# First step of a state recurrence in two halves, row tiles staggered, side products cut into pieces, tail in smaller parts

**Profiler page.** One profiled execution on the slowest core, in us unless ns is written; L12 is line 12 of the kernel. 1 busy time (PEld: TensorE's weight loads), 2 busy tenths in 40 slices (PEclk: granted clock), 3 DMA queues, 4 the chain that ended last, 5 costly groups with the idle time before them and its releaser, 6 DMA issues.

```text
span 77.4 us, 1637 instructions; the slowest of 8 cores (76.7 to 77.6 us)
## 1 busy us (share of the span) xinstructions
PE 66.9 (86%) x588; PEld 49.4 (64%) x588; DVE 55.1 (71%) x88; ACT 56.5 (73%) x122; POOL 41.5 (54%) x73
## 2 busy tenths in 40 slices
PE   3999969998999999999799999999898959798500
PEld 3998724474675478798579878897786834243300
DVE  1010894766593799999999999996999717856360
ACT  1546575489978599999999559999998414973910
POOL 5100586037994734954579999998589900010000
PEclk9999999999999999999999999999999999999985
DMA  0899999601599993000000000000000000000001
GB/s 1 199 254 197 212 176 376 256 21 30 79 306 263 321 290 147 1 0 0 8 4 0 13 0 0 0 0 0 8 0 0 0 0 0 0 0 0 0 0 68
DMA packets 3063, 6.24 MB, mean 81 GB/s; under 512 B 480, under 2 KB 1776, under 8 KB 2928
## 3 DMA queue, kind: packets, MB, share of 16 engines
q1 hardware_dynamic: 2768, 5.97, 28.0%
q10 hardware_dynamic: 288, 0.18, 0.8%
HBM read 6.01 MB, written 0.14 MB: 80 GB/s over the span
## 4 chain that ended last, share of the span: by engine, by line
PE 57%; ACT 22%; DVE 11%; issue 4%; POOL 3%; DVEq 0%; ACTq 0%; POOLq 0%
PE psum L460 18%; ACT decay L791 9%; PE psum L331 6%; PE psum L523 5%; PE psum L339 4%; POOL conv L931 3%; PE psum L348 3%; DVE h L1146 2%; PE psum L403 2%; PE psum L571 2%; DVE hmax L1209 2%; ACT L889 2%; PE psum L358 1%; PE psum L543 1%; PE psum L427 1%
## 5 line engine op out<-in xcount | busy, mean ns | idle before, releaser
L1146 DVE TENSOR_TENSOR_SCAN h<-decay,psum 128x512 f32<-128x512 f32 x31 | 35.9, 1204 | 4.1 <-PE psum L460 4.1
L969 POOL TENSOR_TENSOR hc<-h,Cb 128x256 f32<-128x256 f32 x31 | 22.4, 729 | 8.9 <-DVE h L1146 7.0
L791 ACT ACTIVATE decay<-dt,negA 128x255 f32<-128x255 f32 x64 | 27.1, 504 | 0.0
L460 PE MATMUL psum<-diag_B,uT 64*128 64x128 f32 x256 | 23.9, 292 | 1.9 <-DVE h L1146 0.4
L460 PEld LDWEIGHTS psum<-diag_B,uT 64*128 64x128 f32 x256 | 18.4, 187 | 6.5 <-issue 3.9
L523 PE MATMUL psum<-ident,hc 64*128 64x64 f32 x128 | 7.8, 229 | 0.0
L523 PEld LDWEIGHTS psum<-ident,hc 64*128 64x128 f32 x128 | 6.2, 142 | 1.3 <-issue 0.3
L1054 DVE SCALAR_TENSOR_TENSOR conv<-psum,vec,conv 128x255 f32<-128x255 f32 (+2 forms) x9 | 4.2, 481 | 2.8 <-ACT conv L695 2.6
L536 PE MATMUL psum<-ones,identb 128*128 128x512 bf16 x26 | 6.1, 379 | 0.0
L331 PE MATMUL psum<-ones 128*128 128x128 f32 x20 | 4.6, 429 | 1.2 <-DVE ones L1046 1.2
L331 PEld LDWEIGHTS psum<-ones 128*128 128x128 f32 x20 | 4.3, 331 | 1.2 <-DVE ones L1046 1.2
(11 more groups left out here) (137 smaller groups left out, 101.8 us busy)
## 6 DMA issues: line engine op xcount, KB each, us to landing
w1f<-in_w SPq DMA_DIRECT2D x2, 512.0 KB, 9.5
w2f<-in_w SPq DMA_DIRECT2D x1, 1024.0 KB, 11.9
Cb<-c_rows SPq DMA_DIRECT2D x1, 768.0 KB, 8.1
wing<-in_wing SPq DMA_DIRECT2D x1, 512.0 KB, 10.1
win<-in_win SPq DMA_DIRECT2D x3, 128.0 KB, 4.2
woutT<-in_woutT SPq DMA_DIRECT2D x1, 384.0 KB, 12.0
xT<-in_xT SPq DMA_DIRECT2D x1, 256.0 KB, 3.9
wx<-in_wx SPq DMA_DIRECT2D x1, 256.0 KB, 6.7
```

What stands on the lines that cost most here:

```text
L460: return lambda half: nc.tensor.matmul(terms[:, :, half * M + r * HALF:half * M + (r + 1) * HALF], uT[rows, c, half, :], diag_B[rows, half ...
L791: a = nc.scalar.activation(decay[:, step % DECAY_RING, j, 1:T], dt[:, c, 1:T], ACT.Exp, scale=negA[:, i:i + 1])
L969: nc.gpsimd.tensor_tensor(hc[:, step % HC_RING, :, :], h[:, step % H_RING, :, M:T], Cb[:, n:n + 2, :], ALU.mult).then_inc(hc_ready, 1)
L1146: nc.vector.tensor_tensor_scan(h[:, step % H_RING, :, :].rearrange("p j t -> p (j t)"), decay[:, step % DECAY_RING, :, :].rearrange("p j t ...
```

**Old kernel.**

| | before |
|---|---|
| time, median of 3 runs | 79.75 us (79.55 to 82.05) |
| profiled execution: its own time, span of its slowest core | 79.38 us, 77.6 us |
| PE, DVE, ACT, POOL busy | 86%, 71%, 73%, 54% of the page's span |
| granted TensorE clock, all cores | 0.983 to 1.000 |
| 19 to 62 us (first input product to last scan): VectorE idle ahead of scans | 4.1 us in 5 waits, all ended by input products of TensorE |
| first scan starts, last scan ends | 20.55 us, 61.33 us |
| one scan of 512 elements | median 1,201 ns |
| copy of B, C rows by VectorE, their store issued | 15.33 us, 15.89 us |

**Computes.**

```python
# x: (4, 256, 256); per layer: three blocks, each added to x and normalised
proj = einsum('blh,eh->bel', x, Win); hs, gate = proj[:, :512], proj[:, 512:]
hs = silu(conv1d(hs, Wconv, causal, 4 taps) + bconv)
dt_in, B, C = split(einsum('bdl,pd->blp', hs, Wx))       # 128, 16, 16
dt = softplus(Wdt @ dt_in + bdt)                         # 512 channels
h = exp(A * dt_t) * h + dt_t * B_t * hs_t                # 512 x 16 states, over the tokens
y = sum_n(h * C_t) + hs * D;  y = y * silu(gate)
x = layernorm(x + y @ Wout.T)
# attention matrix from ctx alone: softmax((ctx Wq + bq)(ctx Wk + bk)^T)
x = layernorm(x + x @ attention^T)
# feed-forward, activations rounded to 8 bits per token, weights to -1, 0, 1 by their mean |w|
h = silu(round_x(x) @ round_w(W1).T);  x = layernorm(x + round_h(h) @ round_w(W2).T)
```

**Patch.** Step 0 is written as two states of 256 elements in banks 2 and 3, each with a scan of its own. From step 1 on the upper row tiles of a step are issued together with the lower ones of the step before (this began at step 3). The prefix factor moves from the B/C rows into a second diagonal pattern, so that the rows are one copy and the first diagonals read PSUM directly; the last of the four B/C products goes behind the dt products. Two u products on GpSimd go behind four diagonal pairs. The gate product is cut from two pieces of 512 columns into four of 256, the query/key and energy products into one per slot, and most side work moves to other slots. The weight signs of W1 leave the slots and go behind the last decays, three of the four W2 scalings behind the last GpSimd state product. In the tail q is rounded, transposed and multiplied in two parts, the second half of the W2 signs goes behind the silu, and h is rounded in three parts (two on VectorE, one on ScalarE) in place of two.

```diff
-H_BLOCKS = [(0, 5), (5, 8)]
+H_PARTS = [(0, 2), (2, 5), (5, 8)]
+H_ORDER = (0, 2, 1)
+H_ON_ACT = 2
-Y_SLOTS = [7, 8, 9, 10, 11, 11, 12, 12, 16, ...
+Y_SLOTS = [9, 9, 10, 10, 11, 11, 12, 12, 16, ...
-PE_AT = {"acc": STEPS + 1, "uT1": 2, "gate": {3: 0, 4: 1}, "qk": 7, "energy": 9, "wsum1": 10, "uT2": 14,
-         "wsum2": 17, "attT": {19: 0, 20: 1}, "add_x": 22, "zT": {22: 0, 24: 1, 30: 2}, "add_z": {24: 0, 26: 1, 32: 2}, "wg": 26}
-ACT_AT = {"uT1": 3, "gate": 5, "w1_abs": 7, "qk": 8, "uT2": 15, "zT": {22: 0, 24: 1, 31: 2}, "ex": 13, "attT": 20,
-          "w2_abs": {12: 0, 16: 1}, "w1_sign": {21: 0, 26: 1}, "wg": 27}
-DVE_AT = {"g2": 6, "energy": 10, "w_mean": {11: 0, 18: 1}, "w_inverse": {12: 0, 19: 1}, "srec": 14,
-          "z": {13: 0, 20: 1, 27: 2}}
-POOL_AT = {"u3": 6, "diag_srec": 14, "G": 20, "w1_scale": {13: 0, 15: 1, 17: 2, 18: 3}, "w2_scale": {24: 0, 26: 1, 28: 2}}
-ACC_STEP = STEPS - RING
+PE_AT = {"acc": STEPS + 1, "uT1": 4, "gate": {5: 0, 6: 1, 7: 2, 8: 3}, "qk": {9: 0, 10: 1}, "energy": {12: 0, 13: 1},
+         "wsum1": 11, "uT2": 15, "wsum2": 18, "attT": {19: 0, 20: 1}, "add_x": 22, "zT": {23: 0, 24: 1, 30: 2},
+         "add_z": {25: 0, 28: 1, 32: 2}, "wg": 29}
+ACT_AT = {"uT1": 5, "gate": 9, "w1_abs": 7, "qk": 11, "uT2": 18, "zT": {24: 0, 25: 1}, "ex": 16, "attT": 21,
+          "w2_abs": {13: 0, 16: 1}}
+DVE_AT = {"g2": 10, "energy": 14, "w_mean": {12: 0, 19: 1}, "w_inverse": {13: 0, 20: 1}, "srec": 17,
+          "z": {13: 0, 21: 1, 28: 2}}
+POOL_AT = {"u12": 5, "u3": 6, "diag_srec": 18, "G": 25, "w1_scale": {14: 0, 15: 1, 17: 2, 19: 3}, "w2_scale": {22: 0}}
+ACC_STEP = STEPS - RING + 1
-FILL = {"first": 4, "acc": 10, "up": 12}
+FILL = {"first": 4, "acc": 9, "up": 11}
...
-            return banks[(step + 1) % RING]
+            return banks[(step - 1) % RING]
+        def first_inputs(j):
+            return banks[FIRST_BANK + j][:, 0:T]
...
-                if step < SINGLE:
-                    row_tile(step, 0)(0)
-                    row_tile(step, 0)(1).then_inc(upper_ready, 1)
+                if step == 0:
+                    first_row_tile(0, 0)(0)
+                    first_row_tile(0, 0)(1).then_inc(upper_ready, 1)
+                    pe.wait_ge(upper_ready, 1)
+                    first_row_tile(1, 0)(0)
+                    first_row_tile(0, 1)(0)
+                    first_row_tile(1, 0)(1).then_inc(upper_ready, 1)
+                    first_row_tile(0, 1)(1).then_inc(input_ready, 1)
+                elif step == 1:
+                    pe.wait_ge(upper_ready, 2)
+                    row_tile(1, 0)(0)
+                    first_row_tile(1, 1)(0)
+                    row_tile(1, 0)(1).then_inc(upper_ready, 1)
+                    first_row_tile(1, 1)(1).then_inc(input_ready, 1)
+                elif step < STEPS:
                     pe.wait_ge(upper_ready, step + 1)
-                    row_tile(step, 1)(0)
-                    row_tile(step, 1)(1).then_inc(input_ready, 1)
...
-            for i in range(DC - 2, DC):
-                bc_input(i)
+            bc_input(2)
             for c in range(DC):
                 dt_proj(c)
+            bc_input(3)
+            u_transpose(0)
             bc_transpose()
-            u_transpose(0)
...
+            read_wg()
+            read_z(2)
+            sign_weights(0, 0)
+            read_vT()
+            sign_weights(0, 1)
             nc.scalar.preload_act_table_set("abs_reciprocal_sqrt_and_small")
-            read_vT()
+            read_z(DC - 1)
             sign_weights(1, 0)
-            read_z(DC - 1)
             square_acc()
             second_rstd()
             nc.scalar.preload_act_table_set("silu_and_others")
+            for i in range(UP_PIECES):
+                up_silu(i)
             sign_weights(1, 1)
-            for half in range(2):
-                up_silu(half)
-            scale_h()
-            read_q2()
+            scale_h(H_ON_ACT)
+            read_q2(H_ON_ACT)
...
                 for pair in range(LOW_PAIRS, PAIRS):
+                    if pair == POOL_AT["u12"]:
+                        dt_times_hs(1)
+                        dt_times_hs(2)
...
+            def scan_first_states():
+                dve.wait_ge(tiles_ready, 1)
+                for j in range(2):
+                    dve.wait_ge(input_ready, j + 1)
+                    dve.wait_ge((first_decay_ready, decay_ready)[j], 1)
+                    a = nc.vector.tensor_tensor_scan(h[:, 0, j, :], decay[:, 0, j, :], first_inputs(j), 0.0, ALU.mult, ALU.add)
+                a.then_inc(h_ready, 1)
...
-                nc.vector.tensor_scalar(qv[:, :], bank("acc1")[:, 0:H], qscale[:, 0:1], ROUND16, ALU.mult,
-                                        ALU.add).then_inc(q_ready, 1)
+                for k in range(HK):
+                    nc.vector.tensor_scalar(qv[:, k * P:(k + 1) * P], bank("acc1")[:, k * P:(k + 1) * P], qscale[:, 0:1], ROUND16,
+                                            ALU.mult, ALU.add).then_inc(q_ready, 1)
```

More of the change, by code:

```diff
@@ L42 @@
 ROUND = 1.5 * 2.0 ** 23
-H_BLOCKS = [(0, 5), (5, 8)]
+H_PARTS = [(0, 2), (2, 5), (5, 8)]
+H_ORDER = (0, 2, 1)
+H_ON_ACT = 2
+UP_PIECES = 2
 OFFSET = 2.0 ** 14
@@ L67 @@
     ["proj2", "uT0", "q2T0"],
-    ["proj3", "dt3", "q2T1"],
-    ["dt1"],
-    ["bcR"],
+    ["proj3", "dt3", "q2T2"],
+    ["dt1", "q2T1"],
+    ["bcR", "qT1"],
     ["dt0", "gate", "energy", "wsum2", "vT", "acc1"],
-    ["dt2", "uT1", "qk", "wsum1", "uT2", "attT", "zT0", "zT1", "wg", "zT2", "zT3", "qT", "down"],
+    ["dt2", "uT1", "qk", "wsum1", "uT2", "attT", "zT0", "zT1", "wg", "zT2", "zT3", "qT0", "down"],
 ]
@@ L152, in decoder_layer @@
         ident2 = sb("ident2", [P, HALF])
+        ident2p = sb("ident2p", [P, 2, HALF])
         diag_B = sb("diag_B", [P, 2, N, HALF])
@@ L195, in decoder_layer @@
         qT = sb("qT", [P, HK, M], BF16)
-        g = sb("g", [P, 2, F // 2])
-        hmax2 = sb("hmax2", [P, 2])
+        g = sb("g", [P, UP_PIECES, F // UP_PIECES])
+        hmaxes = sb("hmaxes", [P, UP_PIECES])
         hfloor = sb("hfloor", [P, 1])
@@ L227, in decoder_layer @@
         acc_ready = sem("acc_ready")
+        first_decay_ready = sem("first_decay_ready")
         decay_ready, input_ready = sem("decay_ready"), sem("input_ready")
@@ L234, in decoder_layer @@
         w1q_ready, w2q_ready = sem("w1q_ready"), sem("w2q_ready")
[L235 removed]
+        hq_ready, hv_ready = sem("hq_ready"), [sem("hv0_ready"), sem("hv1_ready"), sem("hv2_ready")]
         srec_ready = sem("srec_ready")
@@ L341, in proj, with gate @@
                 mm.then_inc(full(name), 1)
-            def gate(k):
-                if k == 0:
+            def gate(i):
+                half, k = divmod(i, HK)
+                if i == 0:
                     pe.wait_ge(ld["wing"], 16)
                     wait_free(pe, "gate")
-                mm = nc.tensor.matmul(bank("gate"), xT[:, k, M:T], wing[:, k, :], start=(k == 0), stop=(k == HK - 1))
-                if k == HK - 1:
+                span = slice(half * DI // 2, (half + 1) * DI // 2)
+                mm = nc.tensor.matmul(bank("gate")[:, span], xT[:, k, M:T], wing[:, k, span], start=(k == 0),
+                                      stop=(k == HK - 1), skip_group_check=True)
+                if i == 2 * HK - 1:
                     mm.then_inc(full("gate"), 1)
@@ L379, in bc_transpose, with query_key, energy @@
                 mm.then_inc(full("bcT"), 1)
[L381 to L396, removed]
+            def query_key(i):
+                if i == 0:
+                    pe.wait_ge(ld["ctxT"], 16)
+                    pe.wait_ge(ld["wqk"], 16)
+                    wait_free(pe, "qk")
+                mm = nc.tensor.matmul(bank("qk")[:, i * H:(i + 1) * H], wqk[:, i, :], ctxT[:, :], start=True, stop=True)
+                if i == 1:
+                    mm.then_inc(full("qk"), 1)
+            def energy(t):
+                if t == 0:
+                    wait_read(pe, "qk")
+                    wait_free(pe, "energy")
+                mm = nc.tensor.matmul(bank("energy")[:, t * H:(t + 1) * H], qk[:, 0, t * P:(t + 1) * P], qk[:, 1, :],
+                                      start=True, stop=True)
+                if t == HK - 1:
+                    mm.then_inc(full("energy"), 1)
             def dt_proj(c):
@@ L462, in row_tile, with first_row_tile @@
                     diag_B[rows, half, n:n + 2, :], start=True, stop=True, skip_group_check=True)
+            def first_row_tile(j, r):
+                rows = slice(r * HALF, (r + 1) * HALF)
+                return lambda half: nc.tensor.matmul(
+                    first_inputs(j)[:, half * M + r * HALF:half * M + (r + 1) * HALF], uT[rows, 0, half, :],
+                    diag_B[rows, half, j, :], start=True, stop=True, skip_group_check=True)
             def input_terms(step):
@@ L475, in input_terms @@
                         wait_read(pe, "uT2")
-                    if step >= RING:
+                    if step > RING:
```

(168 more changed lines are left out.)

59 lines of the change are left out of this document (21 added, 38 removed).

**Outcome.** Change in run time: +10.3%.

The changed kernel is slower: 87.68 and 88.07 us against about 79.7 us before, a ratio of 1.103 (95% interval 1.097 to 1.110). The forecast was 77.0 us.

The account below looks back on a forecast made before the run. Between first and last scan VectorE bounds the time (32 scans of about 1.15 us, side operations, waits for TensorE), then a serial tail. Gains of 0.5 + 1.3 + 0.9 = 2.7 us give 77.0 us, range 75.9 to 78.3 us.

Parts of the forecast that it names:

- start: Up to the first scan: with one state first it needs some 0.9 us after the first product, not 1.48; gain 0.5 us.
- gaps: Scans waiting for TensorE's input product: shorter gate pieces should remove most of 1.7 us, leaving 1.2 us of waits; gain 1.3 us.
- tail: After the last scan: W2 signs behind the silu gain 0.5 us, rounding h in three parts 0.4 us.
- The strongest way to the other side: Later B/C store and GpSimd state products: y sums in slots 9 to 12 delay TensorE and scans; about 80.5 us, chance 0.04.

**Why the prediction was wrong.**

**The main cause was not in the forecast at all.** The forecast was 77.0 us, from a sum of three gains (start 0.5, gaps 1.3, tail 0.9 us). The kernel took 87.7 to 88.1 us, mainly because the change puts the diagonals of the softmax's inverse sums into GpSimd's slot 18 (from 14) while TensorE still uses them in its slot 19. TensorE then stood idle for 3.75 us, and scan 19 started 4.87 us late. The kernel before with this chain of side work moved alone took 87.92 us, and the changed kernel with the diagonals back in slot 14 took 80.38 us. The placement is both enough for the loss and needed for nearly all of it (7.5 of 8.2 us).

**The step that failed** is the term for the gaps, in which a scan waits for TensorE's input product. The forecast left 1.2 us of such waits between the steps; the slowest core had 9.9 us of them, and 7.65 us of these in three waits, ahead of scans 19, 20 and 22. Behind the term stands the check of the slot tables. The forecast asked whether slots 9 to 12 would be too full for TensorE, and named one side product that waits for GpSimd, the second transposition of u. It did not ask, for the diagonals and each other side product, whether the engine that makes it gets there before the engine that uses it.

The engines' slots are not the same moment. GpSimd's slot s begins behind scan s, while TensorE runs slot s ahead of scan s-1, because the lower tile of step s-1 is in it. A product that GpSimd makes in slot 18 and TensorE needs in slot 19 closes a loop: scan 18, GpSimd, attention product, input product, scan 19. The rows of before held the measure of it (timelines of GpSimd and TensorE, core 1):

```profile
42.09 0.72 POOL L975 TENSOR_SCALAR diag_srec<-ident,srec 128x128 f32<-128x128 f32 x2
...
46.18 0.73 POOL L969 TENSOR_TENSOR hc<-h,Cb 128x256 f32<-128x256 f32 x1
...
42.99 0.49 PE L425 MATMUL psum<-ident 128*128 128x128 f32 x2
```

With the diagonals in GpSimd's slot 14 they were done at 42.81 us, and TensorE took up the attention product at 42.99 us, so there was no room for four slots more. Slot 18 starts with step 18's states, which GpSimd finished at 46.91 us. With 0.72 us for the diagonals behind them, they would be done 4.6 us after TensorE takes up the attention product, as an estimate from these rows (46.91 + 0.72 - 42.99).

**The loss was larger than the wait.** While TensorE stood still its granted clock fell to 0.50, and on the slowest core it stayed there from about 46.1 to 56.4 us; on the other seven it stayed there for about 7 us. Products of an input step took 1.17 us instead of 0.71, which is as long as a scan, and on the slowest core two more waits of 1.67 and 1.11 us followed (one wait of 0.68 to 1.42 us on the others). With TensorE kept busy through the same wait, by 16 products whose results nobody uses, the clock stayed at 1.0 and the kernel took 84.68 us. That makes some 4.3 us for the wait and 3.2 us for the clock. The time of 84.68 us is a single one; by the rows of the cores the wait costs 4.2 us on each core and the clock 1.6 to 4.3 us, most on the slowest. The Trainium skill, in "TensorE: Matmul & The Clock Gate", section "What's actually happening", says that the array's default state is throttled, at 1.2 GHz, and that activity releases it to 2.4 GHz; the traces agree, with 1.00 before the idle time, 0.50 at its end and after it, and 1.00 in the run where the time was filled.

**The strongest way to the other side named the wrong place.** The forecast saw a slower kernel, at 80.5 us and with a chance of 0.04, through the later store of B and C and full slots 9 to 12. GpSimd waited 0.4 us for the C tile (1.2 us before), and the waits ahead of the scans of steps 9, 11 and 12 came to 1.13 us. So the caution about full slots held in kind, but neither makes a loss of 8 us.

**The forecast gains did not come either**, which the kernel with the diagonals put back shows (80.38 us, 0.9% above the kernel before). From the copy of dt's input on VectorE to the start of the last output operation it takes 61.47 us, and the kernel before 60.70 us. The three parts make up this difference (0.56 - 0.10 + 0.31 us):

- Start, forecast 0.5 us, measured a loss of 0.56 us. From the copy of dt's input on VectorE to the first scan it is 6.20 us before and 6.30 us after, the same in all eight cores; to the second step's scan it is 7.34 and 7.90 us. The forecast allowed 0.9 us from the first product to the first scan, in place of 1.48 us. But an input product with 64 columns takes 284 ns on average, one with 128 columns 292 ns, the lower tile still waits for the upper one, and the first scan still begins 1.5 us after the first product. The split then adds a scan of its own: the next step's scan begins 1.60 us behind the first scan of 256 elements, and 1.14 us behind one of 512. That the later B/C product and the cheaper diagonals (0.42 us, from 0.88) offset each other held.
- Gaps, forecast a gain of 1.3 us, measured 0.5 us (waits between the steps 2.48 us before, 1.97 us with the diagonals put back). Of that only 0.10 us reached the time: from the second step's scan to the end of the last scan it is 39.64 us before and 39.54 us with the diagonals put back. The gate's waits of 1.22 and 0.48 us did go. But a product cut in two costs TensorE more: two gate pieces take 1.26 us (0.63 us each to the product behind), the whole one 1.05 to 1.07 us. Query/key and energy were cut as well and stand close to the y sums and the weight sum; three new waits of 0.53, 0.35 and 0.26 us stand there, ahead of the scans of steps 9, 11 and 12, and further ones of 0.26, 0.41 and 0.16 us in the later slots. No run tested the pieces alone. About 0.5 us of the time came back when the attention matrix was centred four slots earlier.
- Tail, forecast a gain of 0.9 us, measured a loss of 0.3 us from the end of the last scan to the start of the last output operation (13.71 us before, 14.02 us after). The W2 signs no longer stand before the silu, but the silu then waited 0.93 us for TensorE, so only 0.14 us were won where 0.5 us were counted. The change also fills the first half of the product with W1 by the third of its four products, where the kernel before did it by the second; what that costs was not measured alone. The three parts of h's rounding won 0.3 us of 0.4 us. The last y sums came 0.7 us later against the last scan (VectorE's wait for them 1.34 us, from 0.59), because TensorE entered the last slots later against the scans: its last products with Wout there began 1.27 us ahead of the last step's scans in the kernel before, and 0.53 us ahead of them with the diagonals put back.

**What to carry to other kernels.**

When side work is moved in a schedule of slots, look at each pair of maker and user, and count the distance in the moment at which each engine reaches its slot, not in slot numbers: a maker that runs behind the scan and a user that runs ahead of it need several slots between them (here 14 to 19 was enough, 18 to 19 cost 7.5 us, and nothing between was tried). Where a wait falls on TensorE, price it with the clock that it loses afterwards. Before cutting a product or a step into halves for a smoother schedule, look in the rows at what a half costs: here a gate piece of half the columns took 0.63 us of the whole one's 1.06 us, and an input product on half the columns 284 ns of 292 ns.

**What the hardware showed that was not expected.**

- One idle time of 3.7 us on TensorE brought a clock of 0.50 that lasted about 7 us on seven cores and about 10 us on the slowest, where TensorE was busy for 9.67 us of the last 9.82 us at that clock. In the kernel's time the clock cost about 3.2 us, and the wait itself about 4.3 us.
- Cores with the same idle time lost the clock at different points of it. TensorE's work stopped near 43.3 us on core 0 and near 42.7 us on core 1, and the clock fell near 43.9 us on core 0 and only near 46.1 us on core 1. The gap ahead of scan 19 was 4.87 us on both, but core 1 kept the low clock until 56.4 us, core 0 until 50.7 us, and core 1 was the slowest.
- An fp32 product from 64 rows takes 284 ns with 64 columns and 292 ns with 128, on average.
- Making the diagonals four slots late gave the same loss in two quite different schedules (ratios 1.1037 and 1.1033) and the same gap (4.85 and 4.87 us). The wait seems to be set by the loop through scan, GpSimd and TensorE, and not by how the rest is packed.
